# A fused attention, state-space and attention network: the turned probabilities are copied by one engine, and every engine's order is laid out anew

### What does this kernel compute?

```python
q, k, v = split(shift_token(x) @ wqkv)            # 8 heads of 64
q, k = rotary_xpos(l2norm(q) * qs, l2norm(k) * ksc)
sim = einsum(q * 8, k)                            # each window of 64 sees itself and the one before
attn = softmax(where(mask, -big, sim))
x = x + (attn @ v) @ wo
h = layernorm(shift_token(x)) * lg + lb
a, g = split(h @ w1 + b1)                         # 341 each
x = x + (a * gelu(g)) @ w2 + b2
```

### What was edited?

ScalarE copies both halves, as `copy_probs(g, m, half)`, and signals one semaphore `probs_copied`, which stands at 8 per item; VectorE's `copy_high` is gone. The number of calls that TensorE makes, and what each computes, are the same. The lists of all engines are put in another order, the table of PSUM banks is another one, and the extra waits of TensorE follow from both.

```diff
-FIRST_SUM, FIRST_ATTENTION, FIRST_SSM = 3, 4, 10
+FIRST_SUM, FIRST_ATTENTION, FIRST_SSM = 3, 3, 10
...
-        B_P = (0, 3, 6, 0, 1, 6, 3, 7)
+        B_P = (5, 2, 4, 1, 2, 6, 0, 3)
...
-        B_SCORE = ((7, 5), (0, 6), (7, 1), (7, 1))
-        B_T = ((4, 4), (4, 6), (7, 5), (3, 4))
-        B_PV = (0, 4, 1, 3)
+        B_SCORE = ((1, 5), (2, 0), (1, 6), (3, 7))
+        B_T = ((1, 2), (5, 2), (2, 6), (6, 4))
+        B_PV = (3, 4, 7, 4)
...
-                        pe.wait_ge(low_copied, TILES * g + m + 1)
+                        pe.wait_ge(probs_copied, 2 * TILES * g + 2 * m + 1)
                     if p == PAIRS // 2:
-                        pe.wait_ge(high_copied, TILES * g + m + 1)
+                        pe.wait_ge(probs_copied, 2 * TILES * g + 2 * m + 2)
...
-            def copy_low(g, m):
+            def copy_probs(g, m, half):
...
-                act.wait_ge(probs_turned, 2 * TILES * g + 2 * m + 1)
+                act.wait_ge(probs_turned, 2 * TILES * g + 2 * m + half + 1)
                 if g or m >= 2:
                     act.wait_ge(o_ready, TILES * g + m - 1)
-                nc.scalar.activation(prT[:, m % 2, 0:HALF, :], bank(B_T[m][0]), ACT.Copy).then_inc(low_copied, 1)
+                nc.scalar.activation(prT[:, m % 2, half * HALF:(half + 1) * HALF, :], bank(B_T[m][half]), ACT.Copy).then_inc(probs_copied, 1)
...
-            def copy_high(g, m):
-                if not item(g):
-                    return
-                dve.wait_ge(probs_turned, 2 * TILES * g + 2 * m + 2)
-                if g or m >= 2:
-                    dve.wait_ge(o_ready, TILES * g + m - 1)
-                nc.vector.tensor_copy(prT[:, m % 2, HALF:, :].rearrange("p h t -> p (h t)"), bank(B_T[m][1])).then_inc(high_copied, 1)
```

More of the change, by code:

```diff
@@ L82, in build @@
         B_IN_TURN = 3
-        B_IN_CENT = 2
-        B_IN_VAR = 0
-        B_P = (0, 3, 6, 0, 1, 6, 3, 7)
+        B_IN_CENT = 5
+        B_IN_VAR = 2
+        B_P = (5, 2, 4, 1, 2, 6, 0, 3)
         B_KSUM = 6
[L87 to L90, removed]
-        B_SCORE = ((7, 5), (0, 6), (7, 1), (7, 1))
-        B_T = ((4, 4), (4, 6), (7, 5), (3, 4))
-        B_PV = (0, 4, 1, 3)
[L94 to L102, removed]
-        B_S_BU = 7
[L104 to L111, removed]
+        B_SPREAD = (7, 3, 2, 0)
+        B_QSUM = 0
+        B_QTURN = 4
+        B_V = (1, 1, 6, 7)
+        B_SCORE = ((1, 5), (2, 0), (1, 6), (3, 7))
+        B_T = ((1, 2), (5, 2), (2, 6), (6, 4))
+        B_PV = (3, 4, 7, 4)
+        B_WO = 0
+        B_CENT = 6
+        B_VAR = 3
+        B_G = (7, 1, 5)
+        B_U = (2, 7, 1)
+        B_W2 = 4
+        B_S_CENT = 3
+        B_S_VAR = 0
+        B_S_YMS = 5
+        B_S_BU = 7
+        B_S_Y = 5
+        B_S_XMS = 4
+        B_S_GATE = (5, 6, 4)
+        B_S_VAL = (7, 1, 5)
+        B_S_DOWN = 7
+        B_S_CENT2 = 5
+        B_S_VAR2 = 4
+        B_FIN = 3
         X = sb("X", [D, TOKENS])
@@ L341, in step @@
             def step(k):
+                load_values(k - 4)
+                if 2 < k < ITEMS + 2 and (k - 2) % UNITS == 0:
+                    load_1((k - 2) // UNITS)
                 if 1 < k < ITEMS + 1 and (k - 1) % UNITS == 0:
                     load_qk((k - 1) // UNITS)
+                store(k - 19)
                 if 1 < k < ITEMS + 1 and (k - 1) % UNITS == 0:
                     load_v((k - 1) // UNITS)
[L346 to L350, removed]
+                load_input(k - 2)
             for k in range(STEPS):
@@ L610, in step @@
[L610 to L613, removed]
+                if of_unit(k - 10):
+                    if item(k - 4):
+                        pe.wait_ge(k_ready, 4 * (k - 4) + 4)
+                ssm_product(k - 10, "var", "sq", B_S_VAR, mean_w, s_sq[:])
+                if item(k - 5):
+                    pe.wait_ge(probs_copied, 8 * (k - 5) + 6)
+                if item(k - 4):
+                    pe.wait_ge(v_copied, 4 * (k - 4) + 3)
@@ new lines, in step @@
+                turn_probs(k - 5, 3, 0)
+                if item(k - 4):
+                    pe.wait_ge(rq_ready, k - 3)
+                if item(k - 6):
+                    pe.wait_ge(x_done, k - 5)
+                turn_probs(k - 5, 3, 1)
+                if item(k - 4):
+                    pe.wait_ge(k_ready, 4 * (k - 4) + 1)
+                if item(k - 5):
+                    pe.wait_ge(o_copied, 4 * (k - 5) + 3)
+                values_in(k - 4, 3)
+                if item(k - 4):
+                    pe.wait_ge(k_ready, 4 * (k - 4) + 3)
@@ new lines, in step @@
+                if item(k - 4):
+                    pe.wait_ge(k_ready, 4 * (k - 4) + 4)
+                if of_unit(k - 10):
+                    pe.wait_ge(S["ln"], k - 9)
+                scores(k - 4, 1)
+                if item(k - 5):
+                    pe.wait_ge(probs_copied, 8 * (k - 5) + 7)
+                if item(k - 4):
+                    pe.wait_ge(shift_ready, 4 * (k - 4) + 1)
+                if item(k - 4):
+                    pe.wait_ge(v_copied, 4 * (k - 4) + 3)
+                scores(k - 4, 2)
@@ new lines, in step @@
+                if item(k - 5):
+                    pe.wait_ge(probs_copied, 8 * (k - 5) + 8)
+                values_out(k - 5, 3)
+                if item(k - 4):
+                    pe.wait_ge(shift_ready, 4 * (k - 4) + 1)
+                if of_unit(k - 2):
+                    pe.wait_ge(in_ready, k - 1)
+                if of_unit(k - 2):
+                    pe.wait_ge(in_sq, k - 1)
+                project(k - 3, 0)
+                if item(k - 4):
+                    pe.wait_ge(shift_ready, 4 * (k - 4) + 2)
@@ new lines, in step @@
+                if of_unit(k - 2):
+                    pe.wait_ge(in_ln, k - 1)
+                project(k - 3, 1)
+                if item(k - 4):
+                    pe.wait_ge(shift_ready, 4 * (k - 4) + 2)
+                if item(k - 6):
+                    pe.wait_ge(x_added, k - 5)
+                out_project(k - 5)
+                if item(k - 4):
+                    pe.wait_ge(shift_ready, 4 * (k - 4) + 3)
+                turn_probs(k - 4, 0, 0)
+                if of_unit(k - 10):
+                    if item(k - 3):
+                        pe.wait_ge(swap_done, 8 * (k - 3) + 1)
@@ new lines, in step @@
+                ssm_product(k - 10, "yms", "ysq", B_S_YMS, mean_w, s_sq[:])
+                if item(k - 4):
+                    pe.wait_ge(k_ready, 4 * (k - 4) + 2)
+                if item(k - 4):
+                    pe.wait_ge(v_copied, 4 * (k - 4) + 4)
+                if of_unit(k - 10):
+                    pe.wait_ge(S["sq"], k - 9)
+                if of_unit(k - 10):
+                    pe.wait_ge(S["y0"], k - 9)
+                if of_unit(k - 1):
+                    pe.wait_ge(in_copied, k)
@@ new lines, in step @@
+                scores(k - 4, 3)
+                if item(k - 5):
+                    pe.wait_ge(o_copied, 4 * (k - 5) + 4)
+                if item(k - 4):
+                    pe.wait_ge(rq_ready, k - 3)
+                project(k - 3, 2)
+                if item(k - 4):
+                    pe.wait_ge(probs_copied, 8 * (k - 4) + 1)
+                project(k - 3, 3)
+                if item(k - 4):
+                    pe.wait_ge(shift_ready, 4 * (k - 4) + 2)
+                if item(k - 3):
+                    pe.wait_ge(swap_done, 8 * (k - 3) + 2)
@@ new lines, in step @@
+                turn_probs(k - 4, 0, 1)
+                if item(k - 5):
+                    pe.wait_ge(probs_copied, 8 * (k - 5) + 7)
+                if item(k - 4):
+                    pe.wait_ge(shift_ready, 4 * (k - 4) + 3)
+                ln_center(k - 5)
+                if item(k - 4):
+                    pe.wait_ge(shift_ready, 4 * (k - 4) + 1)
+                if item(k - 3):
+                    pe.wait_ge(swap_done, 8 * (k - 3) + 1)
+                if of_unit(k - 10):
+                    pe.wait_ge(S["yln"], k - 9)
@@ new lines, in step @@
+                turn_probs(k - 4, 1, 0)
+                if item(k - 4):
+                    pe.wait_ge(probs_copied, 8 * (k - 4) + 2)
+                turn_probs(k - 4, 1, 1)
+                if item(k - 4):
+                    pe.wait_ge(shift_ready, 4 * (k - 4) + 4)
+                if of_unit(k - 20):
+                    pe.wait_ge(fin_copied, k - 19)
+                ln_var(k - 5)
+                if of_unit(k - 10):
+                    if item(k - 4):
+                        pe.wait_ge(shift_ready, 4 * (k - 4) + 4)
@@ new lines, in step @@
+                ssm_states(k - 10)
+                if item(k - 4):
+                    pe.wait_ge(shift_ready, 4 * (k - 4) + 2)
+                if item(k - 5):
+                    pe.wait_ge(x_added, k - 4)
+                q_sum(k - 3)
+                if of_unit(k - 10):
+                    if item(k - 4):
+                        pe.wait_ge(probs_copied, 8 * (k - 4) + 3)
+                ssm_read_out(k - 10)
+                if item(k - 5):
```

(199 more changed lines are left out.)

422 lines of the change are left out of this document (104 added, 318 removed).

### Where does the old version spend its time?

The page is one execution under the profiler, slowest core; times in us unless marked ns, Lnnn a source line. Parts: engine busy times, 40 slices in busy tenths (PEclk is TensorE's granted clock), DMA queues, the critical chain, the costliest instruction groups (busy, mean ns, idle before and its releaser), DMA issues.

```text
span 739.3 us, 19295 instructions
## 1 busy us (share of the span) xinstructions
PE 685.9 (93%) x6408; PEld 434.1 (59%) x6408; DVE 574.8 (78%) x1913; ACT 573.8 (78%) x1634; POOL 550.1 (74%) x464
## 2 busy tenths in 40 slices
PE   4668899999999999999999999999999999999875
PEld 2336566666666666655655556566666666666533
DVE  3457697979797978969879789788888979797633
ACT  3448596969697888979969969969696969696942
POOL 3869797899879795867837757739997989787400
PEclk9979899999999999999999999999999999999998
DMA  7220120202020302002011020050202011010101
GB/s 205 76 44 17 23 80 8 72 1 59 1 59 1 102 1 65 1 15 45 1 23 37 1 59 2 1 134 3 58 2 46 14 31 31 15 31 1 45 0 58
DMA packets 16049, 27.13 MB, mean 37 GB/s; under 512 B 2312, under 2 KB 9936, under 8 KB 14928
## 3 DMA queue, kind: packets, MB, share of 16 engines
q1 hardware_dynamic: 15952, 25.90, 14.0%
HBM read 8.08 MB, written 1.05 MB: 12 GB/s over the span
## 4 chain that ended last, share of the span: by engine, by line
PE 49%; POOL 23%; issue 16%; DVE 6%; ACT 4%; DMA 0%; SPq 0%; POOLq 0%; DVEq 0%; ACTq 0%
POOL q_sb L1562 6%; POOL pr L1570 6%; PE psum L250 6%; POOL t_sin L1545 5%; PE psum L252 4%; PE psum L251 4%; PE psum L477 4%; PE psum L529 4%; PE psum L451 4%; PE psum L461 4%; PE psum L536 3%; DVE sc L1256 3%; PE psum L490 3%; ACT pr L1010 3%; POOL k_sb L1559 3%
## 5 line engine op out<-in xcount | busy, mean ns | idle before, releaser
L1010 ACT ACTIVATE pr<-sc,shift 128x128 f32<-128x128 f32 x512 | 198.0, 392 | 1.2 <-DVE shift L1256 1.1
L1545 POOL TENSOR_TENSOR t_sin<-t_swap,rope_l 128x512 f32<-128x512 f32 x128 | 162.0, 1285 | 21.7 <-DVE t_swap L1219 21.7
L1570 POOL TENSOR_TENSOR pr<-pr,r_sum 128x512 f32<-128x512 f32 x128 | 132.7, 1043 | 51.5 <-DVE r_sum L1267 51.1
L1256 DVE CUSTOM_DVE_ANT_0 sc<-psum,mask,neg_rq 128x128 f32<-128x128 f32 x512 | 143.7, 346 | 13.6 <-PE psum L451 13.4
L1211 DVE TENSOR_TENSOR t_cos<-psum,rope_l 128x512 f32<-128x512 f32 x128 | 87.0, 680 | 20.8 <-POOL k_sb L1559 9.0
L1010 ACT ACTIVATION_READ_ACCUMULATOR pr<-sc,shift 128x1 f32 x512 | 97.9, 191 | 0.0
L461 PEld LDWEIGHTS psum<-ident,pr 128*128 128x128 f32 x512 | 62.8, 141 | 56.2 <-issue 43.8
L1028 ACT ACTIVATE oT<-psum 128x512 f32<-128x512 f32 x64 | 37.6, 590 | 73.4 <-PE psum L477 73.4
L1219 DVE STREAM_SHUFFLE t_swap<-psum 128x512 f32<-128x512 f32 x128 | 94.5, 738 | 0.0
L1562 POOL TENSOR_TENSOR q_sb<-t_cos,t_sin 128x512 f32<-128x512 f32 x64 | 86.5, 1373 | 0.0
L461 PE MATMUL psum<-ident,pr 128*128 128x128 f32 x512 | 77.9, 275 | 7.7 <-POOL pr L1570 5.5
(11 more groups left out here) (129 smaller groups left out, 1526.5 us busy)
## 6 DMA issues: line engine op xcount, KB each, us to landing
v_a<-v_b SPq DMA_DIRECT2D x16, 512.0 KB, 4.5
v_a<-v_b SPq DMA_DIRECT2D x16, 256.0 KB, 5.2
w_qk<-in_w_qk SPq DMA_DIRECT2D x4, 512.0 KB, 4.3
H<-XS SPq DMA_DIRECT2D x16, 128.0 KB, 3.9
H<-XS SPq DMA_DIRECT2D x16, 127.5 KB, 3.6
w<-in_w SPq DMA_DIRECT2D x4, 341.0 KB, 6.2
X<-in_x SPq DMA_DIRECT2D x4, 256.0 KB, 4.9
w_v<-in_w_v SPq DMA_DIRECT2D x4, 256.0 KB, 4.4
```

The lines of the kernel that those rows point to most:

```text
L1010: e = nc.scalar.activation(pr[:, m % 2, i, :], sc[:, m % 2, i, :], ACT.Exp, bias=shift[:, m % 2, i:i + 1], scale=-1.0, accum_out=p_sum[:, ...
L1256: op = nc.vector.tensor_tensor_reduce(sc[:, m % 2, i, :], psum[:, B_SCORE[m][h], p * 128:(p + 1) * 128], mask[:, m % 2, :], neg_rq[:, m, p ...
L1545: nc.gpsimd.tensor_tensor(seq_view(t_sin[:, c % 2, :]), seq_view(t_swap[:, c % 2, :]), rope_l[:, layer_of(g), t:t + 1, :].to_broadcast([12 ...
L1570: nc.gpsimd.tensor_tensor(p, p, r_sum[:, m % 2, heads].unsqueeze(2).to_broadcast([128, HALF, 128]), ALU.mult)\
```

### What were the times without the change?

| | |
|---|---|
| time, median of 3 | 743.28 us |
| the profiled execution | 741.11 us, its span 739.3 us |
| TensorE matmul (PE) busy | 685.9 us, 93% of the span |
| VectorE (DVE) busy | 574.8 us, 78% |
| ScalarE (ACT) busy | 573.8 us, 78% |
| GpSimd (POOL) busy | 550.1 us, 74% |
| chain that ended last | PE 49%, POOL 23%, issue 16%, DVE 6%, ACT 4% |

### Did it help?

Faster: a run takes 1.2% less time than it did.

The kernel after takes 734.98 us (median of 4 executions, 734.06 to 735.46) against 743.44 us before. The ratio is 0.988, with a 95% interval of 0.9865 to 0.9896: 8.5 us faster.

The account below looks back on a forecast made before the run. The prediction took TensorE to bound the kernel: 743.3 us, less 6 for fewer passages into and out of fp32r groups, plus 1 for extra waits on ScalarE's copies, gave 738 us, range 724 to 754 us.

Parts of the forecast that it names:

- TensorE sets the time: Between 60 and 700 us TensorE was taken as the limit, busy 622.25 of 640 us, its own work unchanged.
- Neither copy lies on TensorE's path as long as ScalarE keeps up: 64 copies leave VectorE (44 us) for ScalarE (38 us), claimed off TensorE's path; ScalarE rises from 531 to some 569 us.
- A passage into or out of an fp32r group costs up to 0.2 us, three groups fewer give about 6 us: TensorE's order: eight fp32r groups per step become five, up to 0.2 us each way per passage; about 6 us gained.
- a third of 19 us: Share counted of the upper figure for fewer TensorE passages over 16 items, since some passages show no cost: about 6 us.
- 1 us of extra waits: Loss set against the gain: waits for ScalarE's copies, which now follow one another instead of running side by side.
- The ends stay as they are: Pipeline filling and draining left unchanged; the last 39.3 us hold 12.6 us of idle TensorE either way.
- The sum: Whole kernel: 743.3 - 6 + 1 = 738 us.
- The rival, ScalarE full in the steps with the state-space block: ScalarE, busy 36.02 of 40 us, gets 2.4 us more; TensorE waits, gain lost, about 755 us; 0.32 for slower.

### Why was the prediction right in its direction and range, and where its steps were wrong?

Forecast were 738 us (724 to 754) and a gain of 5 us; measured were 735.0 us and 8.5 us.

**The main cause.** The kernel got 8.5 us faster mainly because TensorE's new order does the same products in less time, and ScalarE's copies let it do so without new waits. Between the first and the last out-projection, at full clock in both kernels, TensorE was busy for 610.2 us before and for 600.9 after; 1.4 us of the 9.3 are two projection calls that now stand earlier, and 7.9 us are saved work. Its idle time there hardly moved, from 13.4 to 12.3 us. The four combinations of order and copies show which part does what:

| order and banks | high copies on | time, us | first to last out-projection | TensorE busy | idle |
|---|---|---|---|---|---|
| old | VectorE | 743.4 | 623.6 | 610.2 | 13.4 |
| old | ScalarE | 752.4 | 632.7 | 610.1 | 22.6 |
| new | VectorE, the better of two placements | 747.2 | 623.7 | 602.4 | 21.3 |
| new | ScalarE | 735.0 | 613.1 | 600.9 | 12.3 |

The order sets the work: about 610 us with the old one, 601 to 602 with the new one. Work and copies have to fit together, or some 9 us of idle time come in. At the other placement of VectorE's copies the time was 784.8 us. In the old order the copy on ScalarE comes 0.7 us late in each plain item. In the new order the second half of tile 1 is turned into the bank that the high copy of tile 0 has to free first, and VectorE is then in the middle of its mask and rope calls. That VectorE's list is too full there for any placement to work is argued, not shown.

**Where less work shows as time.** In the periods with the state-space block TensorE is full (207.9 of 208.1 us in four periods), and they fell from 208.1 to 204.7 us. In the plain items (those without the block) its work did not set the period: TensorE idled for 0.9 us in each, and with 0.8 us of constant products added to each item the period stayed at 38.4 to 38.5 us; the whole kernel grew by 2.1 us. The same products made the new kernel 7.9 us longer, and most of its plain periods went from 37.1 to 37.9 us. So the change must also have shortened what held the old plain items at 38.4 us. Which chain of waits that was stays open: with the one visible wait (`ha_lo`, 0.6 us) removed by an earlier call on GpSimd the time was 745.6 us, with three other waits in its place.

**Step by step.**

- "TensorE sets the time" did not hold for the plain items of the kernel before, as the added products show. It held for the items with the state-space block, 52.3 us long.
- "Neither copy lies on TensorE's path as long as ScalarE keeps up" was wrong as a rule. ScalarE had time enough on average (531 of 640 us), and still the copies alone cost 7.8 us (752.4 against 744.6 of the kernel before in the same runs), since what counts in an in-order list is when the call comes up.
- "A passage into or out of an fp32r group costs up to 0.2 us, three groups fewer give about 6 us": there was such a saving, 7.9 us, but its reason was misread. The two rows it was taken from stand behind products that use another tile (the part of TensorE's array that a product takes, rows*columns), `values_out` (128*64) and `scores` (64*64); the second does not stand behind an fp32r group at all:

```profile
328.66 0.29 PE L477 MATMUL psum<-prT,v_b 128*64 128x64 f32 x4
328.87 0.50 PE L250 MATMUL psum<-w_v_hi,H_lo 128*128 128x512 f32 x1
329.21 0.40 PE L251 MATMUL psum<-w_v_lo,H_hi 128*128 128x512 f32 x1
329.44 0.40 PE L252 MATMUL psum<-w_v_hi,H_hi 128*128 128x512 f32 x1
329.69 0.60 PE L423 MATMUL psum<-ident,rq_rows 128*128 128x128 f32 x4
...
333.66 1.98 PE L451 MATMUL psum<-k_sb,q_sb 64*64 64x128 f32 x64
335.63 1.10 PE L536 MATMUL psum<-X,center_w 128*128 128x512 f32 x2
```

  Where an fp32 product follows an fp32r group on the same tile (329.44 to 329.69) it costs next to nothing, 0.25 us against 0.23. What costs is the change of tile, about 0.1 us from start to start and not 0.2 (0.34 against 0.23 us behind `values_out`; 0.94 against 0.86 us for the two products at 335.63). Between the first and the last out-projection the tile changes 247 times before and 222 times after (85 and 88 columns counted as the whole array). Summed from start to start, without idle time, the products beside such a change took 6.5 of the 7.9 us less, and those beside a mere change between fp32 and fp32r 0.2 us more. Two runs fit this: one fp32r group more per item in the new kernel, set between two `values_out` and so with two more changes of tile, added 4.8 us of TensorE work and 2.4 us of time; two groups fewer per step in the old order, with as many changes of tile as before (248), saved no work (613.5 us busy against 611.7). No run changed the number of tile changes alone. That a third of 19 us came near 7.9 was luck. The Trainium skill, in "TensorEngine Tiling (Array Packing)", section "Key Properties", says that changing the tiling mode drains TensorE. The rows agree as far as they go: 0.34 instead of 0.23 us for the product that follows `values_out`.
- "1 us of extra waits" had the wrong sign: TensorE's idle time between the first and the last out-projection fell by 1.1 us.
- "The ends stay as they are": they gave back 4.7 us, 2.5 before the first out-projection, where the two projection calls now stand, and 2.2 after the last, where the granted clock is 0.79 against 0.89. The rest of it was not traced.
- The sum came out near because these misses cancel: 7.9 us of work instead of 6, 1.1 us fewer waits instead of 1 more, 1.4 us moved to the start, and 4.7 us lost at the ends make the 5.7 us between the two profiled executions. The other 2.8 us of the measured 8.5 lie in the executions themselves: the profiled one of before was 2.3 us faster than the median, that of after 0.4 us slower.
- The rival, ScalarE full in the steps with the state-space block, did not come about (and 1 us in each of 16 items on 743.3 gives 759 us, not the 755 that it was given). With the copies alone moved ScalarE was busy for 39.64 of 40 us in one stretch there, and the period stayed at 52.3 us all the same. And the new list groups its functions: in the kernel before, `k_log` stood between the GELUs and the SiLUs and `k_exp` between the second SiLU and the third, so that each step with the state-space block loaded six tables instead of three.

The loads, from the groups by line (count, busy, mean ns), before and after:

```profile
L916 ACT ACT_TABLE_LOAD x47 | 60.3, 1283 | 0.8
```

```profile
L944 ACT ACT_TABLE_LOAD x35 | 44.9, 1283 | 0.6
```

Twelve loads less are 15.4 us of ScalarE, against the 36 us that the copies add; the prediction did not look at what the new list does to the loads. The Trainium skill, in "ScalarE activation tables: per-element evaluation and per-set limits", section "What a function is on this engine", gives 1283 ns for a load, and the trace has the same number. From 300 to 500 us, the stretch with the state-space block, ScalarE is busy for less after the change than before, although it makes the copies (PE, PEld, DVE, ACT, POOL), before and after:

```profile
300.00:500.00 200.00, 199.81 (x1667) 119.49 (x1666) 164.76 (x485) 172.07 (x438) 132.72 (x110) 1.00 0.12 30
```

```profile
300.00:500.00 200.00, 198.93 (x1653) 120.39 (x1653) 154.47 (x490) 165.03 (x448) 137.01 (x114) 1.00 0.12 29
```

172.07 us went to 165.03. TensorE is nearly full in both, and what this was worth in time was not isolated.

### What carries over to other kernels?

Compare the engine's busy time between the same two marks of both kernels, at the same clock. Over the whole span TensorE's busy time fell by only 2.6 us (685.9 to 683.3), since the slower ends hid most of the 9.3 us saved between the marks. When TensorE's products are put in another order, count the changes of tile and not the changes of number format.

An engine at 97% busy in a steady stretch is not yet the limit: when every item shows the same small wait, put the same small dead work on that engine, read from the trace how long it takes, and see whether the time grows. Here 0.8 us per item cost 2 us in one kernel and 8 us in the other. Removing the wait that the profile names helps only if no loop behind it is as long. Moving work between engines and laying out order and banks have to be judged together: here each alone was slower than the start, and both together faster.

### What was not expected of the hardware?

Changing between fp32 and fp32r products on the same tile of the array cost TensorE next to nothing in these traces, and changing the tile about 0.1 us: 0.34 instead of 0.23 us for an fp32r product behind `values_out`, 0.94 instead of 0.86 us for two fp32 products behind `scores`, from start to start.

With the new order and VectorE's copies placed late, TensorE waited 2.3 to 2.5 us for one bank in each item, and the kernel took 49.8 us more than the kernel after. From the first to the last out-projection its idle time rose by 32 us and its busy time by 13, at a mean granted clock of 0.98: in about half of the items the clock fell, during this wait or right behind it, to the lower of its two levels (1.2 instead of 2.4 GHz). Two products right behind one such wait took 1.91 us, where the same two take 1.10 at full clock. Waits of 0.9 us per item, as in the kernel before, left the clock at 1.00.
